# Gate and up weight tiles: transposed by DMA transfers instead of by TensorE and ScalarE

## The diff under test

The tile in `q_out` is no longer turned by TensorE and copied by ScalarE. SyncE issues two transposing transfers for each tile, each from a 128 x 512 half in SBUF to its place in `w_gu_t`, in the same queue as its loads and stores and ahead of those of the next step. VectorE waits for them before it overwrites a buffer of `q_out`. The PSUM tile `p_q` and the semaphore of the copies are gone.

```diff
@@ token_table_phase
-        p_q = ps("p_q", [P, 8, P], BF16)
...
+            def transpose_gate_up(u):
+                sp.wait_ge(q_out_done, u + 1)
+                for s in range(2):
+                    c0 = (2 * u + s) * P
+                    sp.dma_start_transpose(w_gu_t[:, :, c0:c0 + P], q_out[:, u % 2, s * D:(s + 1) * D]).then_inc(q_tr[u % 2], 16)
+
...
             for s in range(NT):
                 c = s // 2
+                if s > 0:
+                    transpose_gate_up(s - 1)
                 if s % 2 == 0 and 0 < c < CB - 1:
                     load_w2(c + 1)
...
+            transpose_gate_up(NT - 1)
...
-            def store_gate_up(u):
-                act.wait_ge(q_tr, u + 1)
-                nc.scalar.copy(w_gu_t[:, :, u * 2 * P:(u + 1) * 2 * P],
-                               p_q[:].rearrange("p (k s) h -> p k (s h)", s=2)).then_inc(q_stored, 1)
-
...
-                if s > 0:
-                    store_gate_up(s - 1)
...
-            store_gate_up(NT - 1)
...
-                wait(dve, q_tr, u - 1)
+                wait(dve, q_tr[u % 2], 32 * (u // 2))
                 nc.vector.tensor_tensor(q_out[:, u % 2], q_val[:], q_sign[:, u % 2], ALU.mult).then_inc(q_out_done, 1)
...
-            def transpose_weights(u):
-                pe.wait_ge(q_out_done, u + 1)
-                wait(pe, q_stored, u)
-                for n in range(8):
-                    k, s = n // 2, n % 2
-                    last = nc.tensor.transpose(p_q[:, n], q_out[:, u % 2, s * D + k * P:s * D + (k + 1) * P], identb[:])
-                last.then_inc(q_tr, 1)
-
...
-                if s > 0:
-                    transpose_weights(s - 1)
-            transpose_weights(NT - 1)
...
@@ attention_phase, table_end
             eng.wait_ge(row_done, 4 * CB)
-            eng.wait_ge(q_tr, 2 * CB)
-            eng.wait_ge(q_stored, 2 * CB)
+            for s in q_tr:
+                eng.wait_ge(s, 32 * CB)
```

More of the change, by code:

```diff
@@ L106, in lm_tower @@
                         gathered=[signal(f"gathered{i}") for i in range(len(GROUPS) - 1)],
-                        row_done=signal("row_done"), q_tr=signal("q_tr"), q_stored=signal("q_stored"),
+                        row_done=signal("row_done"), q_tr=[signal(f"q_tr{i}") for i in range(2)],
                         wqkv_lo_done=signal("wqkv_lo_done"), wo_lo_done=signal("wo_lo_done"), signal=signal)
@@ L115, in token_table_phase @@
                       bq, bk, bv, bo, rope_dram, bqkv, bo_bc, rope, ones, den_ones, spread, nm_s, const_in, consts, gathered,
-                      row_done, q_tr, q_stored, wqkv_lo_done, wo_lo_done,
+                      row_done, q_tr, wqkv_lo_done, wo_lo_done,
                       wqkv_raw, wo_raw, wqkv_hi, wqkv_lo, wo_hi, wo_lo, mask_s, mask_t, NB, T, V, E, CB, D, VC, KD, RB, H2, KV, HD, NG, REP, **_):
```

## What the kernel has to compute

```python
# codec table: one hidden row per vocabulary entry (the kernel builds a table of all 4096)
for k in range(8):
    h = einsum('bsd,dh->bsh', embed_table[ids], W1[k]) + b1[k]
    h = gelu(h)
    h = einsum('bsh,hg->bsg', h, W2[k]) + b2[k]
    out += where(cb == k, h, 0)
...
def ternary_quant(w, g=64):
    w = w.astype(bfloat16)
    w_g = w.reshape(-1, g)
    scale = clip(mean(abs(w_g)), 1e-8)
    q = clip(round(w_g / scale), -1, 1)
    return w + stop_gradient((q * scale) - w)
wq_gu = ternary_quant(w_gate_up)               # [4096, 512]
gu = einsum('bsd,hd->bsh', x, wq_gu)           # contracts over d: the kernel needs d on the partitions
```

## Where the time went without the edit

| | before |
|---|---|
| time, median of 3 | 749.33 us |
| profiled execution, own time | 749.18 us |
| its span in the profile | 747.4 us |
| TensorE busy in the span | 713.3 us (95%) |
| VectorE busy | 498.2 us (67%) |
| ScalarE busy | 374.3 us (50%) |
| TensorE turns of the tile into p_q, 128 | 9.8 us busy |
| ScalarE copies of p_q to w_gu_t, 16 | 16.2 us busy |
| bytes moved by DMA in the span | 44.24 MB |

### Its profile

How to read it: one execution, slowest core, us unless ns; L and a number is a source line. 1 busy time by engine, 2 the same in 40 slices (tenths; PEclk the granted TensorE clock), 3 DMA queues, 4 the chain that set the end, 5 groups by cost and what they waited for, 6 DMA issues and landing times.

```text
span 747.4 us, 13651 instructions
## 1 busy us (share of the span) xinstructions
PE 713.3 (95%) x4741; PEld 390.2 (52%) x4741; DVE 498.2 (67%) x895; ACT 374.3 (50%) x537; POOL 150.9 (20%) x143
## 2 busy tenths in 40 slices
PE   8999999878999999999898899999999999999997
PEld 4444444655666666666553454444544454444443
DVE  2877778696898777887777896984245532554651
ACT  5666667315435435344366665673156722666310
POOL 6000000361221221211103331442023310333000
PEclk9999999998999999999999999999999999999999
DMA  8688885360000001000001110000000000000011
GB/s 266 191 224 273 225 257 193 100 169 1 2 1 2 2 0 57 0 0 0 2 1 49 36 57 28 1 1 12 31 15 0 0 21 36 0 0 1 0 57 56
DMA packets 25768, 44.24 MB, mean 59 GB/s; under 512 B 5216, under 2 KB 7040, under 8 KB 25728
## 3 DMA queue, kind: packets, MB, share of 16 engines
q1 hardware_dynamic: 24448, 39.52, 17.1%
q0 software_dynamic: 1280, 4.20, 2.0%
HBM read 31.12 MB, written 12.58 MB: 58 GB/s over the span
## 4 chain that ended last, share of the span: by engine, by line
PE 85%; DVE 7%; ACT 4%; issue 2%; DMA 1%; POOL 0%; DVEq 0%; ACTq 0%; POOLq 0%
PE p_row L476 15%; PE ps_gate L1549 13%; PE ps_up L1549 12%; PE ps_x L959 9%; PE ps_y L1471 7%; PE ps_den L1048 6%; PE ps_den L1038 2%; PE ps_den L1026 2%; DVE rden L826 2%; PE ps_gate L1479 2%; PE ps_y L1479 2%; PE ps_up L1479 2%; PE ps_s L982 1%; PE ps_x L953 1%; PE p_hid L462 1%
## 5 line engine op out<-in xcount | busy, mean ns | idle before, releaser
L476 PE MATMUL p_row<-h,act_t 128*128 128x512 f32 x256 | 114.6, 596 | 0.0
L1222 POOL TENSOR_TENSOR wqkv_raw<-wqkv_raw 128x512 f32<-128x512 f32 x56 | 76.1, 1360 | 126.6 <-ACT wqkv_raw L1288 126.6
L1549 PE MATMUL ps_gate<-x_hi,w_gu_t 128*128 128x512 f16 x256 | 97.8, 382 | 1.1 <-DVE x_lo L1314 1.1
L1549 PE MATMUL ps_gate<-x_lo,w_gu_t 128*128 128x512 f16 x256 | 98.0, 383 | 0.0
L1549 PE MATMUL ps_up<-x_hi,w_gu_t 128*128 128x512 f16 x256 | 97.3, 380 | 0.0
L1549 PE MATMUL ps_up<-x_lo,w_gu_t 128*128 128x512 f16 x256 | 97.0, 379 | 0.0
L1406 DVE TENSOR_TENSOR hid<-ps_up,wqkv_raw 128x512 f32<-128x512 f32 (+1 forms) x64 | 44.2, 690 | 67.7 <-ACT wqkv_raw L1267 34.7
L476 PEld LDWEIGHTS p_row<-h,act_t 128*128 128x128 f32 x256 | 46.8, 190 | 51.0 <-issue 51.0
L1288 ACT ACTIVATE wqkv_raw<-hid 128x512 f32<-128x512 f32 (+1 forms) x64 | 40.3, 629 | 40.5 <-DVE hid L1406 40.1
L681 ACT COPY scale<-ps_den 128x512 f32<-128x512 f32 x15 | 8.8, 587 | 91.5 <-PE ps_den L1038 91.5
L1249 ACT CAST hn_hi<-hn_f 128x512 f32 (+1 forms) x64 | 39.3, 616 | 25.7 <-DVE hn_f L1321 22.0
(11 more groups left out here) (201 smaller groups left out, 1400.4 us busy)
## 6 DMA issues: line engine op xcount, KB each, us to landing
h<-in_L_ffn_w_gate_up_dram SPq DMA_DIRECT2D x16, 512.0 KB, 6.8
token_table<-h SPq DMA_DIRECT2D x32, 256.0 KB, 3.8
h<-in_L_tok_W_dram SPq DMA_DIRECT2D x7, 1024.0 KB, 8.1
qp_raw<-in_L_ffn_w_proj_dram SPq DMA_DIRECT2D x8, 512.0 KB, 3.7
out_dram<-wo_raw SPq DMA_DIRECT2D x16, 256.0 KB, 2.0
b_bc<-in_L_tok_b_dram SPq DMA_DIRECT2D x8, 256.0 KB, 5.8
h<-in_L_tok_W_dram SPq DMA_DIRECT2D x4, 256.0 KB, 3.9
wqkv_raw<-in_L_attn_Wq_dram SPq DMA_DIRECT2D x1, 1024.0 KB, 6.8
```

The costliest lines, as they stand in the source:

```text
L476: last = nc.tensor.matmul(p_row[:, j % 2], act_t[:, c % 2, m, j * P:(j + 1) * P], w2[:, c % 2, m], start=(m == 0), stop=(m == KD - 1))
L1222: nc.gpsimd.tensor_tensor(acc, acc, sq[:, b], ALU.add).then_inc(acc_done, 1)
L1549: last = nc.tensor.matmul(bank[:, b], w_gu_t[:, k, bass.ds(col, P)], x[:, m % 2, k], start=(k == 0 and x is x2_hi), stop=(k == KD - 1 and ...
```

## Measured

The edit saved 0.51% of the run time.

The changed kernel takes 747.78 us as the median of ten runs (745.31 to 749.84), beside 749.33 us (748.22 to 754.34) for the kernel before. The ratio of the two is 0.9949, with a 95% interval of 0.9926 to 0.9972: 3.8 us faster, give or take 1.7. It is an estimate from all the executions and not the quotient of the two medians, which is 0.9979 (the means give 0.9955). Single times of one kernel spread by 4.5 to 6.1 us, so the size of the gain is known less well than its sign. In some executions TensorE's first matmuls are slow and everything behind them comes 3 to 4 us later, which is part of that spread. The profiled execution took 745.68 us, with a span of 743.9 us, 3.5 us under the span before.

A forecast was written before the change was run, and what follows sets the result against it. The prediction took TensorE to bound the kernel while the token table is built. From 749.3 us it took 7.5 us for the turns and added 2 us for slipping loads: 743.8 us, range 740 to 780.

The forecast's parts named there:

- the faster side: Whole kernel: faster than the kernel before by over 0.5%, chance 0.46.
- the slower: Whole kernel: slower than the kernel before by over 0.5%, chance 0.41.
- The main cause: Table stage, 27 to 139 us: TensorE bounds it, and the quantised tile's turns, 0.45 to 0.55 us each, leave its chain.
- ScalarE's copies: Table stage: ScalarE loses sixteen copies of 1.01 us; it had slack, so they bring nothing.
- The size of the removed work: Table stage: fifteen of sixteen turns lie ahead of the last row product, so 15 x 0.5 = 7.5 us leave the chain.
- The price of the transfers: Table stage: 4.2 MB at 3.3 us per MB need 14 us of all engines, about what is idle; slipping loads cost 2 us.
- SyncE to be free for them: Table stage: SyncE waits 89 us on rows and can issue 32 more transfers.
- the forecast's own argument for the other side: Table stage: transposes at a third of the copies' rate want 42 us against 14 idle; stage ends 28 us later, near 770.
- the end of the stage: Start of attention: last tile ready near 140 us, first statistics at 146 us, a store lands in 3.8 us; just fits.

## Review

### Why the prediction was right, and which of its terms were not

The forecast was 743.8 us, 5.5 us under the kernel before, with a range of 740 to 780; measured were 747.78 us as a median, 4.0 us over the forecast, and a ratio of 0.9949, 3.8 us less (3.5 us between the two profiled executions). The direction and the cause held, and three of its terms did not. The forecast gave the faster side a chance of 0.46 and the slower 0.41, so the direction was a close call. The main cause of the gain is that the turns of the quantised tile left TensorE's chain of waits: a pair of steps went from 16.35 to 15.44 us, 6.5 us over the stage, of which the traces show 3.5 left at the end.

**The main cause held.** The forecast said that TensorE bounds the table stage and that the turns of the quantised tile stood in its chain, while ScalarE's copies were free to lose. With TensorE's turns put back into an unread PSUM tile and everything else as changed, the kernel took 1.0014 times the time of before (0.9991 to 1.0036), against 0.9949 without them; its last row product ended at 138.24 us, beside 138.19 before and 133.33 in the changed kernel. So the gain is TensorE's time, and the 14 to 16 us taken off ScalarE's busy time bought nothing.

**The size of the removed work was a little too large.** The forecast took 15 x 0.5 = 7.5 us off the chain. The chain before shows 14 sets ahead of the last row product, not 15 (the tile of the next to last step is turned behind it), eight of 0.45 us and six of 0.55, 6.9 us. And three row products in one piece take 10.50 us where they took 6.92 + 3.49 = 10.41 between turns, so that a pair of steps gained 0.91 us instead of 1.00. Between the third row product and the last the removal was worth 6.5 us.

**The price of the transfers was wrong in both its steps, and the errors cancelled.** The forecast priced the 4.2 MB like copies, 14 us of all engines, and held that to be what was idle. With plain copies of the same bytes the summed packet time did rise by 13 us; with the transposing ones it rose by 33 us. Each transposing transfer also held SyncE for 1.30 us, where a plain copy held it for 0.64. The forecast took SyncE to be free for them, as it waited 89 us on table rows; it came to the load that mattered, W2 of the seventh codebook, 6.6 us after its buffer was free, beside 2.5 before. By the forecast's own argument for the other side (42 us of engines against 14 idle) this would have made the stage bound by transfers and some 19 us longer (33 less 14). It didn't: a share of 67% to 102% was not the engines near their end. The mean of the fourteen 8 us stretches from 27 to 139 us rose from 0.75 to 1.05, single ones to 1.23, and TensorE lost only one stall of 1.2 us plus 0.2 us, ahead of the seventh codebook's rows. The forecast had said 2 us, a guess that came near by luck: its price was too low and its limit too tight. Raw weight tiles came so late that ScalarE waited 25.7 us for them instead of 1.6, but there was slack in that path. The Trainium skill's "DMA: Bandwidth & Descriptors", section "Latency and other measured facts", puts the effective rate of a DMA transpose at 261 GB/s with a non-contiguous middle dimension; this case's traces give 4.2 MB in 33 us of summed packet time of all engines, which is 127 GB/s. That was among other traffic and with packets whose times overlap, so it is not the same measure; for this stage the measured figure decides.

**A term was missing: the clock.** The forecast looked at the end of the stage only for whether the last transposes land in time. They do. What it left out is that TensorE's filler loop used to wait for the last tile. Without the turns the loop starts at once and ends too early; the idle gap ahead of attention grew from 0.69 to 2.18 us, and the first 24 projection matmuls ran at the half clock for most of their way and took 6.02 us instead of 4.44. Four more turns of the loop (22 instead of 18) brought the gap to 0.51 us and the projections to 4.46 us; with TensorE's turns back it was 0.65 us and 4.46 us; with neither turns nor transfers 2.27 us and 7.28 us. So it is the gap, not the transfers. With the longer loop the whole kernel was not shorter by an amount that could be measured (0.9942 against 0.9949): the clock's second fall, near 165 us, came earlier, and counted from the last row product the lead of 1.4 us at 159 us was 0.6 at 170 us and 0.8 at the end.

The sum by the two traces: 6.5 off the turns, 1.4 back for the stall, 0.2 for a later start, 0.1 more from the gather, 1.6 back for the clock, which leaves 3.4 us at the last projection, beside 3.5 us in the span. What the clock took is a loss up to that point; by the run with the longer loop about half of it would have been lost a little later even so. Of the 2 us by which this is less than the forecast 5.5, the missing clock term is 1.6 and the size of the removed work 1.0, while the transfers' 0.4 to 0.6 less than forecast count the other way.

One thing stays open. Whether the stall would vanish with the transfers spread otherwise isn't shown: with the transfers issued behind the loads of their step, W2 was asked for 1.2 us earlier but took 11.2 us to land and not 10.0, and VectorE waited 8.5 us in all for transposes to land before it could write its next tiles; TensorE lost 1.34 us in two stalls (ratio 0.9955). With plain copies there was no stall, so by these traces its cause is the price of transposing; how that splits between SyncE's time and the slower packets was not separated.

### What to carry to other kernels

Work that stands in the chain of a saturated TensorE is worth its time there even when its replacement costs five times as much elsewhere (33 us of summed packet time for 6.5 us of TensorE), as long as the loads behind it have slack; ask which buffer is the tightest, because that one pays. Before taking an instruction out, see what else waited in program order behind it: here a filler loop was timed by the removed turns, and its shift cost 1.6 of the 5.0 us that had been gained when attention's projections began. And a gain ahead of a stretch where the clock falls anyway can be lost there in part: mending the loop won 1.6 us at the projections, of which the trace shows 0.8 at the end.

### What the runs showed of the hardware

- A transposing transfer of 128 KB within SBUF holds SyncE for 1.30 us (median; 1.19 to 2.72), a plain copy of the same bytes for 0.64. Its 256-byte packets take 28 ns each and the copy's 18. The queue's packet time rose by 33 us of all 16 engines for 32 transposes and by 13 us for 32 copies. A transpose lands after 7.2 us (median) in this traffic, a plain copy after 4.1.
- The DMA share of a stretch, the sum of packet times over 16 engines, goes to 1.23, and to 1.27 with the turns kept, without TensorE stalling. A share near 1 didn't mean here that nothing more fitted in.
- GpSimd's fills of 128 x 8192 bf16 values (6.92 us each, two in a row) held a short VectorE operation, a TENSOR_SCALAR on 128 x 16 values, from 86.37 us to the end of the second fill: 7.53 us instead of about 0.2. The row addition behind it took 6.26 us instead of 0.69. The operations that ran beside the first fill alone took 0.68 to 1.21 us as ever, and with 64 small fills it was again the TENSOR_SCALAR that took 2.61 us; why this one and not the others was not tested. A stand-in in an experiment can cost more than what it replaces.
- In some executions TensorE's first matmuls are slow: in the trace with the plain copies the first hidden layer took 2.09 us instead of 1.14 and the first row product 4.78 instead of 3.54, while the granted clock in the records read 1.00. In the two traces that have it the third row product starts 3.4 and 3.8 us later. Single times of the kernel before spread by 6 us (748.49 to 754.51 us in 32 runs); that a late start accounts for most of this is likely but not shown, as its slower executions left no trace. The cause is open.
